# TensorE's loops over the column blocks of two-level products, written with four blocks a round

## The chip, the cores and the metric

The kernel runs on one core of one Trainium2 chip. The metric is the device time of one execution in microseconds (us). A smaller number is better.

## The reference

A recurrent cell (GRU) runs over 64 steps on a batch of 64 rows of 512 features. Its states go through a feed-forward block whose activations and weights are rounded to 8-bit floats, and the result is added to the input.

```python
def cell(h, x):                      # 64 steps, batch 64, D = 512
    gi = x @ W_ih + b_ih             # [64, 1536]
    gh = h @ W_hh + b_hh
    r = sigmoid(i_r + h_r)
    z = sigmoid(i_z + h_z)
    n = tanh(i_n + r * h_n)
    return (1.0 - z) * n + z * h

xf = states.reshape(4096, 512)
qx, sx, sc = reorder_quantize(xf, up_reorder_index)       # rounded to float8 e4m3
g = qlinear(qx, sx, sc, w_gate)[:, down_reorder_index]    # [4096, 1408]
u = qlinear(qx, sx, sc, w_up)[:, down_reorder_index]
t = silu(g) * u
y = qlinear(*reorder_quantize(t, down_reorder_index), w_down)
out = x + y
```

The first steps of the recurrence have to be very accurate, since an error in them changes the 8-bit rounding of everything that follows. The kernel therefore computes the gates of the first six steps from products cut into exact pieces.

## The kernel before

The work has three parts in order of time. First the recurrent weights and the first operands are cut into pieces of float16 and written out to DRAM (`w_rows`, `pieces`). Then come the exact steps t = 0 to 5 (`EXACT = 6`). Then one loop runs the remaining steps, with the feed-forward block on tiles of 128 rows in their shadow, and a short tail finishes the last tiles.

The change is in the exact steps. There a product of a state (or an input row) with a weight matrix is a sum over the contraction index k, which is 512 long and is cut into `NBK = 32` column blocks of `BK = 16`. `m` says which product it is: 0 for the input's, 1 for the state's. `u` is the half of the gate columns. The running sums `run[m][u]` stay in four PSUM banks over all 32 blocks.

Two kinds of chain exist. Steps t = 0 and t = 1 (`FINE = 2`) use the two-level chain, `pair_chain(t)` (line 1168), which does both products side by side. The other products use `sum_chain(t, m)` (line 1243), whose loop body has four blocks and which the change leaves alone. TensorE's program calls `pair_chain(0)`, a sum chain, `pair_chain(1)`, and then only sum chains, from line 1348 on.

In the two-level chain one `term(m, kk)` (line 1185) stands for one k. It has 8 small matmuls of whole parts (`add_whole`, line 1173), 8 of low parts (`add_low`, line 1181) and 8 more of whole parts, each of 64 rows by 32 columns on 384 columns. Every matmul has its own weight load, a separate instruction. A block of one m is 16 terms, so 384 matmuls and 384 weight loads. The loop at line 1195 (`pe.Fori(0, NBK)`) has one block of each m as its body, 768 matmuls and 768 weight loads, and runs 32 rounds. The Python loops over m, kk, u and j are written out in the program; only the `Fori` is a loop that the engine itself runs, with a branch back at the end of each round.

Before each block of one m TensorE waits for six things (lines 1203 to 1209). They are the two bases that VectorE (`next_base`, line 1420) and ScalarE (`bases`, line 1067) copy out of the running sum of the block before (`base_v`, `base_a`), the low weights (`w_in`), the whole weights (`whole_in`), and the one-hot operands that GpSimd makes (`hot_ok`, line 959). The weights are loaded by the SP queue (`load`, line 860) into one buffer for each m. The thresholds are the loop's index times a step, plus a constant, worked out in registers (`compute_val`).

SP, GpSimd and ScalarE run their own loops over the same blocks with `pair_blocks` (line 809), one block of both m a round. VectorE's `chain_bases` (line 1504) is written out in full. None of these is touched.

Of the kernel before, what the change touches and what calls it, by code (L numbers as in the profile page):

```python
# [41 lines left out]
BK = 16  # L42
BUFS = 4
PAIR = 2
SK = 8
W3, WX, W1, W2, W0, W00 = range(6)
W_KINDS = 6
# [34 lines left out]
def build(nc, x, cond, w_ih, w_hh, b_ih, b_hh, w_gate, w_up, w_down, up_idx, dn_idx, out):  # L82
# [14 lines left out]
    with ctx:  # L97
        def sb(name, shape, dt=F32):
            return ctx.enter_context(nc.sbuf_tensor(name, shape, dt))
# [37 lines left out]

        WHOLE_W, WHOLE_HOT = PAIR * 4 * (G3 // 4) // 2, PAIR * 2 * BK * B // 2
        second_shared = sb("second_shared", [P, WHOLE_W + WHOLE_HOT])
# [18 lines left out]
        NBK = D // BK  # L158
        SUBS = BK // SK
        UC = G3 // 2 // 2  # L160
# [3 lines left out]
        WHOLE_KINDS = len(WHOLE_ROWS)  # L164
        LOW_SEL = B - SK
        WHOLE_SEL = (WHOLE_KINDS - 1) * SK

        with ExitStack() as ex:
            def esb(name, shape, dt=F32):
                return ex.enter_context(nc.sbuf_tensor(name, shape, dt))  # L170

            w_rows = nc.dram_tensor("w_rows", [2 * NBK, SUBS * W_KINDS * SK, G3], F16, kind="Internal").ap()
            scale = esb("scale", [P, OPERANDS])
            unscale = esb("unscale", [P, 2])
            low_mask = esb("low_mask", [P, BK], F16)
            sum_mask = esb("sum_mask", [P, SK], F16)
            sum_scale = esb("sum_scale", [P, SK])
            whole_mask = esb("whole_mask", [P, 2, BK], F16)
# [170 lines left out]
            with ExitStack() as sx:  # L349
                def ssb(name, shape, dt=F32):  # L350
                    return sx.enter_context(nc.sbuf_tensor(name, shape, dt))

                def ssem(name):
                    return sx.enter_context(nc.semaphore(name))
# [295 lines left out]
            with ExitStack() as sx:  # L650
# [7 lines left out]
                low_hot = ssb("low_hot", [P, BUFS, BK, B], F16)  # L658
                whole_w = second_shared[:, 0:WHOLE_W].bitcast(F16).rearrange("p (m h q c) -> p m h q c", m=PAIR, h=2, q=2)
                whole_hot = second_shared[:, WHOLE_W:].bitcast(F16).rearrange("p (m s k b) -> p m s k b", m=PAIR, s=2, k=BK)  # L660
                state = ssb("state", [P, HALF])
# [58 lines left out]
                w_in = [ssem(f"w_in{b}") for b in range(BUFS)]  # L720
                whole_in = [ssem(f"whole_in{b}") for b in range(PAIR)]
                whole_ok = ssem("whole_ok")
                hot_ok = ssem("hot_ok")
                run_ok = [ssem("run_ok0"), ssem("run_ok1")]
                base_v = [ssem("base_v0"), ssem("base_v1")]
                base_a = [ssem("base_a0"), ssem("base_a1")]
# [16 lines left out]
                LOADED = 16 * 4  # L743
                WHOLE_LOADED = 16 * 2 * SUBS * 2

                def stage_of(t, m):

                    return next(n for n, stage in enumerate(STAGES) if (t, m) in stage)

                def first_block(n):  # L750

                    return sum(NBK * len(stage) for stage in STAGES[:n])

                def block_no(t, m, c):

                    n = stage_of(t, m)
                    return first_block(n) + (2 * c + m if len(STAGES[n]) == 2 else c)

                def fine_no(t, m, c):

                    return 2 * NBK * t + 2 * c + m
# [30 lines left out]
                def loaded_before(n, buf):  # L792

                    return sum(NBK * LOADED if len(stage) == 2 else NBK // BUFS * LOADED
                               for stage in STAGES[:n] if len(stage) == 1 or buf < PAIR)

                def emptied(t, m, c):

                    return block_no(t, m, c) + BUFS + 1 - (PAIR if len(STAGES[stage_of(t, m)]) == 2 else BUFS)

# [19 lines left out]
                with nc.Block() as block:  # L820
# [339 lines left out]
                    def _(pe):  # L1160
# [7 lines left out]
                        def pair_chain(t):  # L1168
                            rows = [slice(u * B, (u + 1) * B) for u in range(2)]

                            def add_whole(m, u, sign, kk):
                                for j in range(4):
                                    last = nc.tensor.matmul(run[m][u][j * Q:(j + 1) * Q, :], whole_hot[rows[u], m, sign, kk, j % 2 * Q:(j % 2 + 1) * Q],  # L1173
                                                            whole_w[rows[u], m, j // 2, j % 2, :],
                                                            start=False, stop=True, skip_group_check=True)
                                return last

                            def add_low(m, u, kk):
                                for j in range(4):
                                    at = (kk // SK * 2 + j // 2) * UC  # L1180
                                    nc.tensor.matmul(run[m][u][j * Q:(j + 1) * Q, :], low_hot[rows[u], m, kk, j % 2 * Q:(j % 2 + 1) * Q],  # L1181
                                                     low_w[rows[u], m, at:at + UC],
                                                     start=False, stop=True, skip_group_check=True)

                            def term(m, kk):
                                for u in range(2):
                                    add_whole(m, u, 1, kk)
                                for u in range(2):
                                    add_low(m, u, kk)
                                for u in range(2):  # L1190
                                    last = add_whole(m, u, 0, kk)
                                    if kk == BK - 1:
                                        last.then_inc(run_ok[u], 1)

                            with pe.Fori(0, NBK) as c:
                                for m in range(2):
                                    based = c * 2 + (fine_no(t, m, 0) + 1)
                                    w_ready = c * LOADED + (loaded_before(stage_of(t, m), m) + LOADED)
                                    whole_ready = c * WHOLE_LOADED + (t * NBK + 1) * WHOLE_LOADED
                                    hot_ready = c * 2 + (block_no(t, m, 0) + 2)  # L1200
                                    for value in (based, w_ready, whole_ready, hot_ready):
                                        pe.compute_val(value)
                                    for u in range(2):
                                        pe.wait_ge(base_v[u], fine_no(t, m, 0) + 1)
                                        pe.wait_ge(base_v[u], based)
                                        pe.wait_ge(base_a[u], based)
                                    pe.wait_ge(w_in[m], w_ready)
                                    pe.wait_ge(whole_in[m], whole_ready)
                                    pe.wait_ge(hot_ok, hot_ready)
                                    for kk in range(BK):  # L1210
                                        term(m, kk)

                        def turn_pair(tile):

# [133 lines left out]
                        for t in range(FINE):  # L1348
                            if t > 0:
                                pick(t)  # L1350
                            for m in range(2):
                                need(pe, gates_ok[m], (X_ORDER.index(t) if m == 0 else t) * 2)
                                clear(t, m)
                            pair_chain(t)
                            pe.wait_ge(gates_ok[0], 2 * X_ORDER.index(t) + 2)
                            clear(t + FINE, 0)
                            sum_chain(t + FINE, 0, turn_behind(t + 1, NBK - BUFS))
# [1076 lines left out]
```

## Time and profile before

| | |
|---|---|
| median of 3 runs | 2822.06 us (2819.82 to 2827.29) |
| the profiled execution, its own time | 2824.27 us |
| its span, first to last instruction | 2822.4 us |
| mean granted TensorE clock | 0.966 of full speed |
| TensorE (PE) busy | 2535.3 us, 90% |
| VectorE busy | 1681.7 us, 60% |
| GpSimd (POOL) busy | 1246.9 us, 44% |
| ScalarE busy | 1140.3 us, 40% |
| two-level chain of t = 0 | 146.93 to 685.23 us |
| two-level chain of t = 1 | 783.72 to 1318.81 us |

PE is TensorE. The two chains that the change touches fill 538 and 535 us of the span. A busy figure of TensorE adds up matmuls that overlap, so for a rate one takes the start times in the timeline. "issue" as the releaser of an idle stretch means that the engine waited for no semaphore that the profile shows. [...]

### The profile page before, as it was taken

How to read it: one execution, taken by the hardware profiler on the slowest of the kernel's cores; microseconds unless marked ns; L12 is line 12 of the kernel's file. 1: busy time of each engine (PE TensorE's matmuls, PEld its weight loads, DVE VectorE, ACT ScalarE, POOL GpSimd, SP SyncE). 2: the span in 40 equal slices, each digit the busy share in tenths (PEclk: the TensorE clock that was granted, in tenths of full speed). 3: DMA queues.
4: the chain of work that ended last, by engine and by line, in shares of the span. 5: the costliest groups of instructions: out<-in, count | busy, mean ns of one | idle time of the engine just before them, and what ended most of it. 6: DMA issues, size and time to landing. Idle time of an engine off the chain costs nothing. (4 is left out here: it accounts for less than half of the span.)

```text
span 2822.4 us, 154118 instructions
## 1 busy us (share of the span) xinstructions
PE 2535.3 (90%) x67445; PEld 1639.7 (58%) x67445; DVE 1681.7 (60%) x3398; ACT 1140.3 (40%) x2317; POOL 1246.9 (44%) x613
## 2 busy tenths in 40 slices
PE   2088999999989999999999999999996999999995
PEld 1066777777767877777676564655642444444442
DVE  8852222224822222224846889867592888888887
ACT  1322222225822222225702333323233777777774
POOL 0156666664146666665062360714501233333334
PEclk8599999999999999999999999999998999999998
DMA  6833222224622222225665353443532233332322
GB/s 196 242 86 82 71 73 72 70 75 102 150 66 74 71 72 75 71 72 132 189 144 137 101 153 114 130 155 102 160 107 94 71 96 87 87 95 80 96 63 55
DMA packets 234856, 293.95 MB, mean 104 GB/s; under 512 B 69581, under 2 KB 194023, under 8 KB 233895
## 3 DMA queue, kind: packets, MB, share of 16 engines
q1 hardware_dynamic: 212743, 240.84, 31.8%
q10 hardware_dynamic: 18304, 36.19, 3.7%
q0 software_dynamic: 3680, 15.21, 1.9%
q8 instruction: 81, 1.33, 0.2%
q14 instruction: 48, 0.39, 0.0%
HBM read 231.61 MB, written 60.45 MB: 103 GB/s over the span
## 5 line engine op out<-in xcount | busy, mean ns | idle before, releaser
L1173 PE MATMUL psum<-second_shared 64*32 64x384 f16 x32768 | 1026.3, 324 | 48.4 <-issue 27.7
L1181 PE MATMUL psum<-low_w,low_hot 64*32 64x384 f16 x16384 | 818.7, 324 | 8.8 <-issue 8.8
L1424 DVE TENSOR_SCALAR second_shared<-psum 32x384 f16<-32x384 f32 x496 | 272.2, 549 | 754.3 <-PE psum L1173 747.1
L1173 PEld LDWEIGHTS psum<-second_shared 64*32 64x32 f16 x32768 | 594.5, 93 | 208.3 <-issue 81.0
L974 POOL TENSOR_TENSOR low_hot<-first_shared,sum_mask 128x1024 f16<-128x1024 f16 x256 | 500.6, 1956 | 419.8 <-ACT first_shared L1064 231.2
L968 POOL TENSOR_TENSOR second_shared<-first_shared,whole_mask 128x2048 f16<-128x2048 f16 x128 | 462.3, 3612 | 440.7 <-PE psum L1173 351.9
L1073 ACT ACTIVATE second_shared<-psum 32x384 f16<-32x384 f32 x496 | 239.4, 483 | 807.4 <-PE psum L1173 801.4
L1263 PE MATMUL psum<-low_w,low_hot 64*64 64x384 f16 x12288 | 519.0, 327 | 15.9 <-POOL low_hot L974 9.9
L1263 PEld LDWEIGHTS psum<-low_w,low_hot 64*64 64x64 f16 x12288 | 375.4, 108 | 152.4 <-POOL low_hot L974 10.9
L1181 PEld LDWEIGHTS psum<-low_w,low_hot 64*32 64x32 f16 x16384 | 316.0, 93 | 68.5 <-issue 11.2
L2054 PE MATMUL psum<-first_shared,hT 128*64 128x256 f32 (+1 forms) x1856 | 313.5, 490 | 0.0
L329 PE MATMUL psum<-w_x,x_cols 128*64 128x512 f32 (+1 forms) x1856 | 306.3, 487 | 6.8 <-ACT psum L294 6.8
L2249 POOL TENSOR_TENSOR store<-store 128x512 f32<-128x512 f32 (+1 forms) x96 | 156.2, 1655 | 317.3 <-ACT store L2170 317.2
L2054 PEld LDWEIGHTS psum<-first_shared,hT 128*64 128x64 f32 x1856 | 128.6, 137 | 180.3 <-issue 155.2
L329 PEld LDWEIGHTS psum<-w_x,x_cols 128*64 128x64 f32 x1856 | 132.2, 137 | 172.0 <-issue 143.8
L2075 PE MATMUL psum<-quantised,store 128*128 128x512 f16 (+1 forms) x768 | 170.8, 366 | 15.4 <-ACT store L2156 8.2
L1092 ACT ACTIVATE low_hot<-first_shared,sum_scale 128x128 f16 x512 | 156.6, 389 | 24.5 <-POOL low_hot L974 8.1
L2075 PEld LDWEIGHTS psum<-quantised,store 128*128 128x128 f16 x768 | 69.4, 99 | 93.7 <-issue 16.9
L308 ACT ACTIVATE x_out<-psum 128x512 f32<-128x512 f32 x58 | 34.6, 597 | 192.6 <-PE psum L329 192.6
L2255 POOL TENSOR_TENSOR store<-store 128x512 f32<-128x512 f32 x32 | 40.7, 1273 | 109.0 <-DVE store L2339 107.9
L2095 PE MATMUL psum<-quantised,store 128*128 128x512 f16 x352 | 85.2, 393 | 2.4 <-ACT store L2163 2.4
L1518 DVE SCALAR_TENSOR_TENSOR ex_gates_h<-psum,unscale,bias 128x384 f32<-128x384 f32 x12 | 6.9, 613 | 122.0 <-PE psum L1263 108.4
(290 smaller groups left out, 2643.4 us busy)
## 6 DMA issues: line engine op xcount, KB each, us to landing
low_w<-w_rows SPq DMA_DIRECT2D x384, 144.0 KB
low_w<-w_rows SPq DMA_DIRECT2D x256, 120.0 KB
second_shared<-w_rows SPq DMA_DIRECT2D x1024, 24.0 KB, 1.8
x_gates<-x_out ACTq DMA_DIRECT2D x58, 384.0 KB, 2.4
xg<-x_gates SPq DMA_DIRECT2D x58, 384.0 KB, 3.2
low_w<-w_rows SPq DMA_DIRECT2D x256, 72.0 KB
low_w<-w_rows SPq DMA_DIRECT2D x384, 48.0 KB
w_rows<-quantised SPq DMA_DIRECT2D x24, 384.0 KB, 4.3
```

Source lines behind the costliest of these rows:

```text
L329: last = nc.tensor.matmul(banks[1][n % 2][part][half * B:(half + 1) * B, :], lhs, parts(w, k, half)[part], start=False, stop=True, skip_gr ...
L968: nc.gpsimd.tensor_tensor(whole_hot[:, buf].rearrange("p s k c -> p (s k) c"), whole_a[:, m, bass.ds(c, 1), :].to_broadcast([P, 2 * BK, B] ...
L974: nc.gpsimd.tensor_tensor(low_hot[:, buf].rearrange("p (s k) b -> p s k b", s=SUBS), low_a[:, slot, bass.ds(c, 1), :, :].rearrange("p a s ...
L1073: last = nc.scalar.activation(whole_w[u * B:u * B + Q, m, 1, bq, :], run[m][u][(2 + bq) * Q:(3 + bq) * Q, :], ACT.Copy, scale=1.0 / HIGH_ONE)
L1092: last = nc.scalar.activation(low_hot[:, buf, k::SK, :], low_a[:, ROWS_X2, bass.ds(c, 1), :, :].rearrange("p a s b -> p (a s) b"), ACT.Cop ...
L1173: last = nc.tensor.matmul(run[m][u][j * Q:(j + 1) * Q, :], whole_hot[rows[u], m, sign, kk, j % 2 * Q:(j % 2 + 1) * Q], whole_w[rows[u], m, ...
L1181: nc.tensor.matmul(run[m][u][j * Q:(j + 1) * Q, :], low_hot[rows[u], m, kk, j % 2 * Q:(j % 2 + 1) * Q], low_w[rows[u], m, at:at + UC], sta ...
L1263: last = nc.tensor.matmul(run[m][u][half * B:(half + 1) * B, :], low_hot[own, buf, kk, :], low_w[own, buf, at:at + UC], start=False, stop= ...
L1424: last = nc.vector.tensor_scalar(whole_w[u * B:u * B + Q, m, 0, bq, :], run[m][u][bq * Q:(bq + 1) * Q, :], 1.0 / HIGH_ONE, None, ALU.mult)
L2054: last = nc.tensor.matmul(dst, lhs, w, start=False, stop=True, skip_group_check=True)
L2075: last = nc.tensor.matmul(dst[:, 0:w], qhT[:, k, :], qgu[:, k, base + o:base + o + w], start=k == 0, stop=k == KD - 1)
L2249: nc.gpsimd.tensor_tensor(t_t[:, s], u_t[:, s], silu_t[:, s], ALU.mult).then_inc(t_ok, 1)
```

## The change

The loop runs over groups of `ROUND_BLOCKS = 4` blocks, 8 rounds instead of 32, and the four blocks of a group are written out one after another in its body. The thresholds follow: the loop's index is multiplied by four times the old step, and the block's place j in the group goes into the constant. Each block still has the same waits and the same 384 matmuls for each m, in the same order.

```diff
+ROUND_BLOCKS = 4
...
-                            with pe.Fori(0, NBK) as c:
-                                for m in range(2):
-                                    based = c * 2 + (fine_no(t, m, 0) + 1)
-                                    w_ready = c * LOADED + (loaded_before(stage_of(t, m), m) + LOADED)
-                                    whole_ready = c * WHOLE_LOADED + (t * NBK + 1) * WHOLE_LOADED
-                                    hot_ready = c * 2 + (block_no(t, m, 0) + 2)
-                                    for value in (based, w_ready, whole_ready, hot_ready):
-                                        pe.compute_val(value)
...
-                                    for kk in range(BK):
-                                        term(m, kk)
+                            with pe.Fori(0, NBK // ROUND_BLOCKS) as n:
+                                for j in range(ROUND_BLOCKS):
+                                    for m in range(2):
+                                        based = n * (2 * ROUND_BLOCKS) + (fine_no(t, m, j) + 1)
+                                        w_ready = n * (ROUND_BLOCKS * LOADED) + (loaded_before(stage_of(t, m), m) + (j + 1) * LOADED)
+                                        whole_ready = n * (ROUND_BLOCKS * WHOLE_LOADED) + (t * NBK + j + 1) * WHOLE_LOADED
+                                        hot_ready = n * (2 * ROUND_BLOCKS) + (block_no(t, m, j) + 2)
+                                        for value in (based, w_ready, whole_ready, hot_ready):
+                                            pe.compute_val(value)
...
+                                        for kk in range(BK):
+                                            term(m, kk)
```

## Rows read from the trace of the kernel before

**Rows 1.** The page: each engine's busy time, share of the span, instructions.

```profile
PE 2535.3 (90%) x67445; PEld 1639.7 (58%) x67445; DVE 1681.7 (60%) x3398; ACT 1140.3 (40%) x2317; POOL 1246.9 (44%) x613
```

**Rows 2.** Who waited for whom, 171 to 685 us: total us, times, longest.

```profile
ACT second_shared L1073 <- PE psum L1173: 381.3, 60, 16.0
DVE second_shared L1424 <- PE psum L1173: 364.8, 60, 15.7
PE psum L1173 <- issue: 12.2, 28, 0.5
PE psum L1173 <- DMA second_shared<-w_rows: 9.1, 2, 8.6
```

**Rows 3.** TensorE's timeline: start, us, count, [idle before]; two terms of 24 matmuls.

```profile
408.08 0.36 PE L1181 MATMUL psum<-low_w,low_hot 64*32 64x384 f16 x8
...
408.57 0.36 PE L1181 MATMUL psum<-low_w,low_hot 64*32 64x384 f16 x8
```

**Rows 4.** The same timeline, the first matmuls behind two loop edges.

```profile
407.92 0.36 PE L1173 MATMUL psum<-second_shared 64*32 64x384 f16 x8 [0.45 <-issue]
...
424.27 0.36 PE L1173 MATMUL psum<-second_shared 64*32 64x384 f16 x8 [0.45 <-issue]
```

**Rows 5.** The timeline where each chain begins and where its successor begins.

```profile
146.93 0.52 PE L1173 MATMUL psum<-second_shared 64*32 64x384 f16 x8 [8.19 <-DMA second_shared<-w_rows]
...
685.23 0.50 PE L1166 MATMUL psum<-zero_row,zeros 128*128 128x384 f16 x2
...
783.72 0.36 PE L1173 MATMUL psum<-second_shared 64*32 64x384 f16 x8 [2.68 <-DVE second_shared L1418]
...
1318.81 0.50 PE L1166 MATMUL psum<-zero_row,zeros 128*128 128x384 f16 x2
```

**Rows 6.** The timeline in the first round: two of four stops; the last in chain two.

```profile
157.08 0.34 PE L1181 MATMUL psum<-low_w,low_hot 64*32 64x384 f16 x4 [0.65 <-issue]
...
161.28 0.51 PE L1173 MATMUL psum<-second_shared 64*32 64x384 f16 x14 [1.00 <-issue]
...
809.19 0.51 PE L1173 MATMUL psum<-second_shared 64*32 64x384 f16 x12 [1.21 <-issue]
```

**Rows 7.** Between these stretches: us, PE busy (matmuls), PEclk, DMA share, GB/s.

```profile
157.06:161.26 4.20, 3.12 (x126) 1.00 0.23 62
161.26:164.99 3.73, 2.79 (x128) 1.00 0.37 90
164.99:168.45 3.46, 2.79 (x128) 1.00 0.05 12
805.17:809.17 4.00, 2.79 (x128) 1.00 0.32 76
```

**Rows 8.** Instruction queue (packets, MB): span; 150-170; each chain; 1398-1405 us.

```profile
q8 instruction: 81, 1.33, 0.2%
...
q8 instruction: 5, 0.08, 1.6%
...
q8 instruction: 6, 0.10, 0.1%
...
q8 instruction: 1, 0.02, 1.0%
```

**Rows 9.** All DMA queues from 200 to 689 us.

```profile
q1 hardware_dynamic: 43897, 36.79, 29.2%
q14 instruction: 4, 0.03, 0.0%
```

**Rows 10.** The timeline at two longer idle stretches, and what follows them.

```profile
793.14 0.50 PE L1181 MATMUL psum<-low_w,low_hot 64*32 64x384 f16 x1 [6.47 <-issue]
...
1404.02 5.33 PE L1263 MATMUL psum<-low_w,low_hot 64*64 64x384 f16 x64 [3.18 <-issue]
```

**Rows 11.** The stretches behind these two, columns as in rows 7.

```profile
793.20:798.90 5.70, 5.70 (x152) 0.50 0.02 6
1404.10:1409.20 5.10, 5.10 (x64) 0.50 1.05 327
```

More of the change, by code:

```diff
@@ L1193, in term @@
                                         last.then_inc(run_ok[u], 1)
-                            with pe.Fori(0, NBK) as c:
-                                for m in range(2):
-                                    based = c * 2 + (fine_no(t, m, 0) + 1)
-                                    w_ready = c * LOADED + (loaded_before(stage_of(t, m), m) + LOADED)
-                                    whole_ready = c * WHOLE_LOADED + (t * NBK + 1) * WHOLE_LOADED
-                                    hot_ready = c * 2 + (block_no(t, m, 0) + 2)
-                                    for value in (based, w_ready, whole_ready, hot_ready):
-                                        pe.compute_val(value)
[L1203 to L1209, printed above, removed]
-                                    for kk in range(BK):
-                                        term(m, kk)
@@ new lines, in pair_chain @@
+                            with pe.Fori(0, NBK // ROUND_BLOCKS) as n:
[7 more added lines that the diff above has]
+                                            pe.compute_val(value)
+                                        for u in range(2):
+                                            pe.wait_ge(base_v[u], fine_no(t, m, 0) + 1)
+                                            pe.wait_ge(base_v[u], based)
+                                            pe.wait_ge(base_a[u], based)
+                                        pe.wait_ge(w_in[m], w_ready)
+                                        pe.wait_ge(whole_in[m], whole_ready)
+                                        pe.wait_ge(hot_ok, hot_ready)
+                                        for kk in range(BK):
+                                            term(m, kk)
```

## The prediction, made before the changed kernel was run

> **What bounds the kernel now.** I read the page's busy shares first. TensorE is busy for 90% of the span and the next engine, VectorE, for 60% [rows 1]. That is an average, so I asked for the waits inside the first two-level chain [rows 2]. The reader is to see the direction of the arrows there: ScalarE and VectorE each wait for TensorE 60 times, for 381 and 365 us, while TensorE waits 12.2 us for "issue" and 9.1 us for data. The chain runs at TensorE's own pace, and what it gains or loses goes one for one into the end.
>
> Then the timeline, for the pace. Two terms of 24 matmuls start 0.49 us apart [rows 3], so a matmul with its weight load takes 20.3 ns, and a round starts every 424.27 - 407.92 = 16.35 us [rows 4]. 768 matmuls need 15.6 us of it; the idle stretch at the loop's edge is 0.45 us, and the rest (0.3 us) is the edge's modelled end and the step between the two m. Two chains take 538.3 and 535.1 us [rows 5], 1073.4 us together.
>
> Last I looked at how the first round differs from the later ones, because that is where a program's code is new to the engine. In the first chain's first round TensorE stops four times, for 0.65 to 1.00 us, and in the second chain's for up to 1.21 us, each time with "issue" as releaser, in the middle of a term [rows 6]. No wait stands in the code at those places. Between two such stops lie 126 to 128 matmuls each time [rows 7], with their weight loads 256 instructions. The instruction queue q8 moves 81 packets with 1.33 MB in the whole span, 16 KB each, and 5 of them land between 150 and 170 us [rows 8]. So code comes in pages of 256 instructions (64 bytes each), and the stops are waits for the next page. They come 4.20, 3.73, 3.46 and 4.00 us apart, mean 3.85 us, where 128 matmuls need 128 x 20.3 ns = 2.60 us. A page that isn't there costs 1.25 us even though it is asked for ahead of its use.
>
> From the second round on there are no such stops. q8 does not appear at all between 200 and 689 us [rows 9], and each chain as a whole has 6 of its packets [rows 8]. The present body is 1536 instructions of matmuls and weight loads plus a few of control, 6.0 pages. It is fetched once and stays for 32 rounds.
>
> **The change part by part.**
>
> *Loop edges.* Of 31 edges in a chain 24 go, 48 in both. At 0.45 us each this is 21.6 us. It is the most that the edges can give, and it comes only if TensorE's pace stays 20.3 ns.
>
> *The thresholds.* The same registers are worked out and the same waits made for each block, from constants that differ. Now they stand between matmuls at the step from m = 0 to m = 1, where they leave no idle stretch over 0.3 us in the timeline. I cost the new ones at nothing; 48 loop edges turn into such steps, and at 0.1 us each, if nothing hid them, both chains would give back 5 us.
>
> *The body's size.* It becomes 4 x 2 x 384 = 3072 matmuls and 3072 weight loads, 24 pages, and with some ten control instructions for each of eight blocks 24.3 pages. The trace shows that 6 to 7 pages can stay; it shows no loop of this size. If the code store holds fewer than 25 pages and the oldest goes first, then by the time of the branch back the first page is gone, and so is each next one when it is wanted. Every round then runs like the first round does now.
>
> [...]
>
> *The price of a page.* The shortest interval seen is 3.46 us and the longest 4.20 us [rows 7]. I take the mean, 3.85 us. The interval does not depend on what TensorE does with the page, as long as it needs less than that. 24.3 pages are 93.6 us, and a round starts and ends inside a page, which costs half a page's work more, 1.3 us (estimate). That is 94.9 us, against 4 x 16.35 = 65.4 us for the same four blocks now.
>
> *The branch back.* Its target is no longer there, and what was asked for ahead is the page behind the loop. The trace has two longer "issue" stretches, 6.47 and 3.18 us [rows 10], the second with a q8 packet in it [rows 8]. I take the middle, 4.8 us, and keep 3.2 and 6.5 as ends. [...] One edge then costs 6.0 us, and a chain has 7 of them.
>
> *The sum.* A chain is 8 x 94.9 + 7 x 6.0 = 801 us, two are 1602 us. The entry into the second chain keeps its 6.47 us stop and the slow clock after it, about 7 us above what the model has, and the first chain starts at the low clock, 1 us: 1610 us. Before it was 1073 us. The difference is +537 us. The 8.6 us wait for weights in the first chain [rows 2] is hidden behind this and is not added again. The other engines have slack now and get more: two of them wait 365 us and more already [rows 2]. What follows the chains starts later and is itself unchanged. 2824.3 + 537 = 3361 us for an execution like the profiled one, which stood 2.2 us above the median; I say 3359 us.
>
> *Bounds.* With 3.46 us a page the sum is 152 us lower, with 4.20 us it is 136 us higher (24.3 x 16 pages). The edges move it by 14 x 1.6 = 23 us either way.
>
> **The rivals.**
>
> *The large body stays.* For it: no loop in the trace shows a limit, only that 6 pages fit. Against it: nothing either, except that 25 pages are four times as much. Then only the first round is slow, with 24 stops of 1.25 us, 30 us in place of 5 us for the four now, and 24 edges fewer give back 10.8 us. That is +14 us a chain and +28 us for both, so 2850 us.
>
> *Pages come in time, and this side is faster.* In a long straight run the fetch might get more than one page ahead, so that a page is there within the 2.60 us in which the one before it is used up; the branch's target would have to be kept too. It decides from that point on: with pages under 2.60 us and an edge under 21.6 / 14 = 1.5 us, the time falls below the present one, at best by 21.6 us, to 2801 us. Against it stand four intervals of 3.46 to 4.20 us in a straight run [rows 7], one of them with DMA engines 0.05 busy, so the fetch is not slow for lack of bandwidth. [...] If pages come in time but the branch misses, 14 edges of 6 us make it 2885 us.
>
> *The clock falls for good.* With 2.60 us of work in 3.85 us TensorE might lose its upper level in more than the stretch behind an edge. For it: both longer stops brought it down. Against it: through the short stops it stayed at 1.00 [rows 7]. [...]
>
> *Part of the body stays.* If the store doesn't drop the oldest page first, up to 7 pages survive in 14 rounds, 7 x 14 x 1.25 = -122 us, so 3237 us.
>
> **How the numbers follow.** The forecast, all pages anew in every round, gets 0.76. Part stays: 0.07. The clock falls for good: 0.06. The large body stays, or pages come in time with a miss at the branch: 0.07 together. Pages in time and edges cheap: 0.04. The range reaches from 3190 to 3540 us; it holds the forecast with its page prices and the case of a part that stays, and leaves out some 0.18. What can be told from no change is 0.3%, 8.5 us. Faster by more than that is 0.04, the same 0.01, slower 0.95.
>
> **What would show it.** q8 should have some 25 packets in each of 16 rounds, about 400 in place of 12, so close to 470 for the whole span. The timeline should show "issue" stops of 0.7 to 1.3 us about every 128 matmuls in all rounds, and one of 3 us or more before each of the 14 branch targets, with PEclk at 0.5 behind it. The first chain should last about 800 us. The rate between stops should stay 20.3 ns a matmul; VectorE, ScalarE and GpSimd should wait longer for TensorE and do the same work. I am wrong if q8 still has some 50 packets in the chains or fewer, if the interval between stops in later rounds isn't near 3.85 us, or if TensorE now waits for bases, weights or one-hots.

## The result: 17% slower, because a round's code no longer stays in TensorE's store

| | before | after |
|---|---|---|
| median | 2822.73 us (4 runs, 2819.82 to 2827.29) | 3301.93 us (4 runs, 3289.1 to 3305.55) |
| ratio | | 1.169, 95% interval 1.1665 to 1.1715 |
| profiled execution / its span | 2824.27 / 2822.4 us | 3289.1 / 3287.3 us |
| first chain | 538.3 us | 763.5 us |
| second chain | 535.1 us | 772.8 us |

The forecast was 3359 us with a range from 3190 to 3540. The time lies 57 us under the forecast and inside the range.

The page after, in this order: each engine's busy time, share of the span and instructions [rows 1], the instruction queue with its packets and MB [rows 8], and two of its costliest groups (busy and mean ns, then the idle time before them and its releaser):

```profile
PE 2641.4 (80%) x67445; PEld 1581.8 (48%) x67445; DVE 1681.9 (51%) x3398; ACT 1140.8 (35%) x2317; POOL 1244.1 (38%) x613
...
q8 instruction: 467, 7.65, 1.0%
...
L1174 PE MATMUL psum<-second_shared 64*32 64x384 f16 x32768 | 1112.8, 330 | 295.3 <-issue 280.8
L1182 PE MATMUL psum<-low_w,low_hot 64*32 64x384 f16 x16384 | 907.9, 330 | 117.4 <-issue 117.2
```

The work is the same: 67445 matmuls, 3398 VectorE instructions, 2317 and 613. What is new is 386 more instruction packets (467 in place of 81) and 398 us of idle TensorE that no semaphore ends, where these two groups had 36.5 (27.7 and 8.8). TensorE's busy figure rose by 106 us although no matmul was added. A matmul's modelled end lies some 0.3 us behind its start, mostly beside the next ones; at each of some 380 stops nothing lies beside it, which would be about that much (an estimate).

The timeline of TensorE about the first branch back, then three stops in a late round of the second chain (start, us, count, [idle before]); it answers to [rows 4, 6, 10]:

```profile
240.46 0.51 PE L1174 MATMUL psum<-second_shared 64*32 64x384 f16 x13 [0.93 <-issue]
...
244.82 0.35 PE L1174 MATMUL psum<-second_shared 64*32 64x384 f16 x8 [3.52 <-issue]
...
252.17 0.34 PE L1174 MATMUL psum<-second_shared 64*32 64x384 f16 x4 [0.45 <-issue]
...
1228.72 0.34 PE L1182 MATMUL psum<-low_w,low_hot 64*32 64x384 f16 x3 [0.95 <-issue]
...
1232.69 0.51 PE L1174 MATMUL psum<-second_shared 64*32 64x384 f16 x13 [0.76 <-issue]
...
1236.44 0.35 PE L1174 MATMUL psum<-second_shared 64*32 64x384 f16 x5 [0.95 <-issue]
```

Stretches of the same timeline, columns as in [rows 7]: between stops, one whole round of each chain, and the 4 and 3 us behind the first branch:

```profile
1228.74:1232.69 3.95, 3.10 (x126) 1.00 0.21 60
1232.71:1236.44 3.73, 2.78 (x130) 1.00 0.32 83
244.90:339.40 94.50, 70.60 (x3080) 0.97 0.25 65
1108.50:1205.90 97.40, 70.73 (x3080) 0.97 0.19 53
244.90:248.90 4.00, 4.00 (x120) 0.57 0.35 91
249.00:252.00 3.00, 2.72 (x132) 1.00 0.41 87
```

The stops that only the first round had before are now in every round, with the same 126 to 130 matmuls between them. The two rounds shown, of four blocks each, take 94.5 and 97.4 us, where four blocks took 65.4. The instruction queue in the first whole chain, and in one round of it (339 to 434 us):

```profile
q8 instruction: 198, 3.24, 1.8%
...
q8 instruction: 25, 0.41, 1.8%
```

The trace records every instruction of TensorE, also register arithmetic, waits and branches: between two branches back 3072 weight loads, 3072 matmuls and 43 others, 6187 in all or 24.2 pages of 256. The first round's stops lie behind 372, 498, 626 and 754 matmuls in the first chain and behind 376, 501, 629 and 757 in the second. Of the others 6 stand ahead of a round's first matmul and 5 at the next block step, so the first chain's stops lie behind 6 + 2 x 372 = 750, 11 + 2 x 498 = 1007, 1263 and 1519 instructions, 256 apart to about one. By them the body begins 239 and 246 instructions ahead of a page's end and touches 25 pages. A round fetches 25.

Not all pages cost the same. Of the next two stretches, each from one stop to the next, the first holds the step from one block to the next, with its register arithmetic and its waits, and the second does not:

```profile
312.27:316.48 4.21, 2.93 (x125) 1.00 0.22 57
319.93:323.39 3.46, 2.79 (x129) 1.00 0.11 26
```

Over both chains 105 such stretches with a block step last 4.15 us in the mean and 225 without one 3.74 us; together 3.87 us. The other engines only wait longer (171 to 911 us; it answers to [rows 2]):

```profile
ACT second_shared L1074 <- PE psum L1174: 598.7, 60, 12.8
DVE second_shared L1426 <- PE psum L1174: 583.3, 61, 12.5
...
PE psum L1174 <- issue: 131.0, 118, 3.8
```

### The profile page after: what moved, and what is told of

Same layout as the page of the kernel before. It is cut to its first block and busy times, and to the rows that moved or that the text cites. A ratio compares the mean times of both kernels' runs of the same rounds, so it can differ in the third digit from the quotient of the medians.

```text
span 3287.3 us, 153974 instructions
## 1 busy us (share of the span) xinstructions
PE 2641.4 (80%) x67445; PEld 1581.8 (48%) x67445; DVE 1681.9 (51%) x3398; ACT 1140.8 (35%) x2317; POOL 1244.1 (38%) x613
## 5 line engine op out<-in xcount | busy, mean ns | idle before, releaser
L1174 PE MATMUL psum<-second_shared 64*32 64x384 f16 x32768 | 1112.8, 330 | 295.3 <-issue 280.8
L1182 PE MATMUL psum<-low_w,low_hot 64*32 64x384 f16 x16384 | 907.9, 330 | 117.4 <-issue 117.2
L1174 PEld LDWEIGHTS psum<-second_shared 64*32 64x32 f16 x32768 | 606.5, 94 | 562.6 <-issue 413.8
L1182 PEld LDWEIGHTS psum<-low_w,low_hot 64*32 64x32 f16 x16384 | 350.9, 94 | 232.4 <-issue 160.9
L2335 DVE SCALAR_TENSOR_TENSOR q<-grid,val 128x1408 f16<-128x1408 bf16 x32 | 74.9, 2342 | 0.0
```

## The experiments

Throughout, "pages touched" is counted in the traces, in the same way: a round's length is the number of TensorE's instructions recorded between two branches back, and the stops of a chain's first round show where its pages end, to about one instruction. In the kernel before a round has 768 weight loads, 768 matmuls and 13 others, 1549 in all. Its first chain stops behind 372, 498, 626 and 754 matmuls and its second behind 135, 516 and 644: the loops begin 239 and 20 instructions ahead of a page's end and touch 7 pages each. The first chains of e_two, e_ten, e_seven and the padded loops stop behind the same 372, 498 and 626. e_pad96, e_pad320, e_pad96_moved, e_pad96_eight and e_short were run once each.

**Half the size: two blocks a round (e_two).**

```diff
-ROUND_BLOCKS = 4
+ROUND_BLOCKS = 2
```

> Two blocks a round instead of four: a body of 12.2 pages of 256 instructions, 16 rounds, half as many blocks written out. Theory (the body is larger than the code store, and each round fetches every page it touches, one at a time, every 3.87 us): 13 pages a round, 16 x 13 x 3.87 = 805 us a chain where the changed kernel has 763 and 773, some 416 to 450 instruction packets of q8 in the two chains; about 3370 us, so slower than four blocks a round. Rival A (the cost grows with the blocks written out, by the thresholds and waits between matmuls): half the loss or less, about 3060 us. Rival B (a body of 12 pages still fits): about 2835 us and q8 near 100 in the whole span.

Measured: 3405.24 us, ratio 1.2078 (1.2055 to 1.2100). It is slower than four blocks a round, as the theory had it and rivals A and B not. The two chains take 801 and 847 us. Their instruction packets, first chain and second:

```profile
q8 instruction: 206, 3.38, 1.8%
...
q8 instruction: 222, 3.64, 1.8%
```

A round has 3095 instructions. The first loop stops behind 372, 498 and 626 matmuls and touches 13 pages; the second stops behind 511, 639 and 767, so it begins 10 instructions ahead of a page's end and touches 14. 16 x 13 = 208 and 16 x 14 = 224: the packets count the pages touched, less two in each chain. The second chain is 45 us longer with the same instructions in its loop. In the changed kernel, where both loops touch 25 pages, the second is only 9 us longer, so most of the 45 us comes from where the loop happens to lie.

**No loop at all (e_all).**

```diff
-                            with pe.Fori(0, NBK // ROUND_BLOCKS) as n:
-                                for j in range(ROUND_BLOCKS):
+                            n = 0
+                            if True:
+                                for j in range(ROUND_BLOCKS):      # ROUND_BLOCKS = 32
...
-                                        for value in (based, w_ready, whole_ready, hot_ready):
-                                            pe.compute_val(value)
```

> All 32 blocks written out, no loop and no branch in the two chains, thresholds as constants. Theory (pages come one at a time every 3.87 us, branch or not): 194 pages a chain, 752 us, so about 3270 us, 30 us under four blocks a round, with stops of about 1.3 us at every 128 matmuls to the end. Rival C (it is the taken branch that breaks the fetch, a straight run is hidden): no stops, the 0.45 us edges gone too, about 2795 us. Rival A (cost of thresholds worked out in registers): there are none here, so it would be at or below 2822 us.

Measured: 3218.62 us, ratio 1.1403 (1.1374 to 1.1432). Two chains (columns as before), the packets of the first, and two stops in the middle of it:

```profile
146.70:880.90 734.20, 546.60 (x24568) 0.99 0.24 59
979.90:1711.50 731.60, 548.85 (x24569) 0.99 0.23 59
```

```profile
q8 instruction: 192, 3.15, 1.8%
```

```profile
600.11 0.36 PE L1174 MATMUL psum<-second_shared 64*32 64x384 f16 x8 [0.97 <-issue]
603.59 0.36 PE L1182 MATMUL psum<-low_w,low_hot 64*32 64x384 f16 x8 [0.69 <-issue]
```

There is no branch, no register and no repeated page in this code, and the stops are all there: rivals A and C fall. A page comes every 3.8 us (734.2 / 192) in straight code, over 190 pages long. No more than one is fetched ahead: behind the stop that ends at 600.11 us one packet starts, at 601.25 us, it lands at 602.32 us, and the next starts at 605.22 us, behind the stop that ends at 603.59 us. It is 83 us faster than the changed kernel, more than the 30 us that I expected. By the profiled chains it is 70 us (1536 against 1466). Two things are gone here at once, the 14 branches back and the thresholds worked out in registers. The stretches from stop to stop tell them apart: with a block step they last 3.89 us here against 4.15 us in the changed kernel, without one 3.77 against 3.74 us. So some 30 us (112 steps of 0.26 us) are the register arithmetic with its waits, and 40 us are left for the branches, 2.9 us each (estimates). The first chain's mean granted clock was 0.99, with 2.6 us of work in each 3.8 us: the short stops did not bring it down.

**Size alone, the loop otherwise as before (e_pad96, e_pad320).** Into the kernel before, not the changed one:

```diff
+PAD = 96                                       # 320 in e_pad320
...
+                            def pad():
+                                for n in range(PAD // 4):
+                                    for j in range(4):
+                                        nc.tensor.matmul(run[1][n % 2][j * Q:(j + 1) * Q, :], zeros[rows[n % 2], 0:Q],
+                                                         low_w[rows[n % 2], 1, 0:UC],
+                                                         start=False, stop=True, skip_group_check=True)
...
+                                    if m == 1:
+                                        pad()
                                     for kk in range(BK):
                                         term(m, kk)
```

> The kernel before (one block a round, 32 rounds) with 96 matmuls of zero weights and their weight loads added in each round, ahead of the block of m = 1: 192 instructions more, a body of 6.8 pages in place of 6.05. Both theories, if a body of 6.8 pages fits: 96 x 20.3 ns = 1.95 us a round, +125 us, 2949 us, q8 stays near 81. If the store holds no more than the 7 pages that the loop touched before and this body touches 8: every page anew, 32 x 8 x 3.87 = 991 us a chain, about 3730 us, and q8 near 590.

> The kernel before with 320 such pairs in each round: 640 instructions more, a body of 8.55 pages, nothing else of the change (one block a round, the same loop, the same thresholds). Theory (size against a store of about 8 pages): every round fetches its 9 or 10 pages, 32 x 9.5 x 3.87 = 1176 us a chain, about 4100 us, q8 near 680. Rival A (blocks written out, thresholds) and rival B (bodies of up to 25 pages would fit but for something else in the change): only the added work, 320 x 20.3 ns = 6.5 us a round, +416 us, 3240 us, q8 near 85.

e_pad320 took 3987.99 us: 1131 and 1102 us a chain and 318 packets in each, 10 a round where its body of 2189 instructions touches 9 pages (the second chain's first stops lie behind 452, 580 and 708 matmuls). One block a round and the thresholds of before, and all of the loss and more is there. Size alone does it, and rivals A and B of that run fall.

e_pad96 took 3334.61 us and split. Its two chains have the same loop of 1741 instructions, and yet (columns as before, then the packets of each):

```profile
148.00:747.50 599.50, 576.60 (x27641) 0.99 0.26 68
848.00:1827.30 979.30, 690.70 (x27644) 0.86 0.18 46
```

```profile
q8 instruction: 6, 0.10, 0.1%
q8 instruction: 285, 4.67, 2.2%
```

The first chain costs what the added matmuls cost (+61 us; 32 x 1.95 = 62), the second 380 us more than that. The first loop stops behind 372, 498, 626 and 754 matmuls, as before, and touches 7 pages. The second stops behind 295, 420, 548, 676 and 804, the added ones counted in, so it begins 84 instructions ahead of a page's end and touches 8. It fetches 9 a round (285 packets in 32 rounds), one more than it touches.

**Moving that loop within its page (e_pad96_moved).**

```diff
+AHEAD_OF_LOOP = 58
...
+                            if t == 1:
+                                for _ in range(AHEAD_OF_LOOP):
+                                    nc.tensor.matmul(run[0][0][0:Q, :], zeros[rows[0], 0:Q], zero_row[rows[0], :],
+                                                     start=False, stop=True, skip_group_check=True)
                             with pe.Fori(0, NBK) as c:
```

> The kernel with 96 pairs added in each round, and 58 matmuls of zero weights (116 instructions) ahead of the loop of the second chain, so that its body of 1741 instructions begins 231 instead of 91 instructions ahead of a page's end... by the theory it then touches 7 pages instead of 8, and the second chain falls from 979 us to the first one's 600 us: about 2950 us, q8 near 85. Rival D (length alone, 6.8 pages): no change, about 3335 us and q8 near 362. Rival E (it was the DMA traffic or the state of the second chain): no change either.

Measured: 2948.73 us, 1.3 us from the expectation. (This loop stops behind 365, 490, 618 and 746 of its matmuls. By the count above the two places are 84 and 224 instructions ahead of a page's end, not 91 and 231; the pages touched are the same.) The second chain and its packets:

```profile
852.70:1443.20 590.50, 572.41 (x27646) 1.00 0.25 66
```

```profile
q8 instruction: 6, 0.10, 0.1%
```

58 more matmuls, outside the loop, made the kernel 386 us faster. Length alone (rival D) and the second chain's traffic (rival E) are out.

**Breaking the kernel before by its place alone (e_ten, e_seven).** The same lines with 10 and with 7 in place of 58, and no padding in the loop.

> The kernel before with nothing but ten matmuls of zero weights (20 instructions, 0.2 us) ahead of the loop of the second chain. Theory (what decides is how many pages of 256 instructions a loop touches, 7 at most): by the page stops of the kernel before, the second chain's loop begins 27 instructions ahead of a page's end and is 1549 instructions long, so it touches 7 pages; with 20 more ahead of it it begins 7 ahead of that end and touches 8. The second chain then fetches 9 pages a round as the one with 96 pairs added did, about 33 us a round where 16.35 us are now: 1050 us in place of 535, so about 3330 us, q8 near 360. The first chain stays at 538 us. Rival D (the store is a matter of the body's length alone, 6.05 pages fit): 2822 us, q8 81. Rival A likewise 2822 us.

Measured: 2823.45 us, ratio 1.0002 (0.9985 to 1.0019). No effect. My count of 27 instructions ahead of the page's end, read from the order of records in the trace, was off: the registers' instructions are recorded ahead of matmuls that still queue (the branch of the kernel before at 406.95 us, ahead of the round's last 8 matmuls at 407.11 us). By the stops the loop began 20 ahead of the end, so ten pairs put it exactly on a page, with 7 touched; it now stops behind 125, 506 and 634 of its matmuls. The run decided nothing.

> As the kernel with ten zero matmuls ahead of the second chain's loop, with seven. Counted in the compiled program, with 12 instructions ahead of it (what the stops of the two first chains give), the second loop of the kernel before begins 20 instructions ahead of a page's end, with ten it begins exactly at a page, and with seven 6 ahead of the end: its 1549 instructions then touch 8 pages, the last of them for 7 instructions. Theory (7 pages fit, 8 do not): the second chain fetches 8 pages a round, 32 x 8 x 3.8 = 973 us in place of 535, about 3260 us in all, q8 near 330, the first chain 538 us as before. Rival D (the ten showed that place does not matter, only length does): 2823 us, q8 81.

Measured: 2826.89 us, ratio 1.0018 (1.0005 to 1.0031), 6 packets in the second chain. This loop stops behind 128, 509, 637 and 765 of its matmuls, so it does touch 8 pages, with 6 instructions in the first and 7 in the last, and it stayed. My "7 fit and 8 do not" was wrong. What e_pad96 had and this one has not is a ninth page, fetched behind the loop: it leaves its last page after 7 instructions, e_pad96 after 121.

**Eight pages with a short last part (e_pad96_eight).** e_pad96_moved with 78 in place of 58.

> The kernel with 96 pairs added in each round, with 78 zero matmuls ahead of the second chain's loop. Its body of 1741 instructions then touches 8 pages, as the one that fell into fetching did, but with 184 instructions in the first and 21 in the last page, where that one had 84 and 121. Theory, mended after the kernel with seven zero matmuls kept its 8 pages: the store holds 8 pages, and what broke the loop was a ninth, the page behind the loop, which is asked for when TensorE works long enough in the last page (121 instructions, 1.2 us, but not 7 or 56). With 21 instructions in the last page the branch comes first, the 8 pages stay: 2950 us, q8 near 83. Rival H (8 touched pages are too many, and the seven were kept by some chance of a few instructions): fetching in every round, about 3335 us, q8 near 362.

Measured: 3143.82 us, halfway between the theory's 2950 and rival H's 3335. The rounds of its second chain alternate (columns as before), and the packets of the second of them follow; in the first (880.6 to 898.8 us) q8 does not appear. The loop stops behind 345, 470, 598, 726 and 854 of its matmuls in its first round, so it begins 184 instructions ahead of a page's end and touches 8:

```profile
880.60:898.90 18.30, 17.71 (x864) 1.00 0.23 65
898.90:929.50 30.60, 20.77 (x887) 0.94 0.16 43
929.50:947.80 18.30, 17.71 (x864) 1.00 0.23 65
947.80:978.40 30.60, 21.66 (x889) 0.89 0.17 43
```

```profile
q1 hardware_dynamic: 1368, 1.18, 14.1%
q8 instruction: 9, 0.15, 2.3%
```

A round that touches 8 pages with not one fetch shows that 8 fit, 8 x 256 = 2048 instructions. Rival H is out. At that round's end two packets start within 1.3 us, around the branch (899.2 to 900.5 us):

```profile
q8 instruction: 2, 0.03, 14.8%
```

The reading that fits is this: the page behind the loop is asked for after all and takes the place of the loop's first page, which is then asked for too, and the whole round is fetched, 9 packets with the one behind. In that round the last page comes late, TensorE gets to the branch without asking for the page behind, and the 8 are complete again. By this reading it is 8 pages, and the one behind the loop counts as soon as it is asked for. How many instructions in the last page are still safe stays open: 7 were, 21 were in every second round, 121 never. The kernel before asks for its page behind too: its first loop has some 30 instructions in its seventh page, and one more packet lands at the end of the second round (between 185 and 200 us). There it is the eighth page and does no harm.

**Four blocks a round in a body that fits (e_short).** In the changed kernel:

```diff
-                                        for kk in range(BK):
+                                        for kk in range(BK - TERMS, BK):     # TERMS = 4
                                             term(m, kk)
```

> Four blocks a round as in the changed kernel, but with only the last 4 of the 16 terms of each block; the other 12 terms are left out, so TensorE does a quarter of the two chains' work. The body is 1579 instructions, 7 pages touched in both chains, with the same 8 blocks written out, the same thresholds, waits and 8 rounds as the changed kernel. Theory: it fits, so q8 is near 81 for the span and there are no page stops after the first round; the chains run at GpSimd's pace, 64 x 5.6 = 356 us each, about 2465 us in all. Rival A (written-out blocks and thresholds cost the time): TensorE has idle stretches with no semaphore behind them in every round, some 117 + 280 us as in the changed kernel or a quarter of it, and q8 stays high.

Measured: 2554.95 us. What TensorE waits for in the first chain from 180 us on, and the packets of the whole span:

```profile
PE psum L1175 <- DMA second_shared<-w_rows: 133.2, 45, 15.6
PE psum L1175 <- DVE second_shared L1427: 29.9, 13, 2.5
PE psum L1175 <- POOL low_hot L976: 7.1, 1, 7.1
```

```profile
q8 instruction: 81, 1.33, 0.2%
```

The body has 1579 instructions. The same written-out blocks, thresholds and edges, and no stretch of "issue" in this window: rival A is out as the cause of the stops. It does not show that the thresholds cost nothing, for TensorE has slack here (it waits 59 times for others), and that would hide some 0.3 us a block. The 90 us above my 2465 come from the pace of the chains, 412 and 386 us; it was set mostly by the loads of the weights, not by GpSimd.

**The fetch without the data's traffic (e_light).**

```diff
+                                if small:                       # from the third block on, t < 2
+                                    for row, kind, kinds in LOW_LOADS:
+                                        at = part * B + row * SK
+                                        sp.dma_start(low_w[at:at + 1, buf, 0:UC], own[0, kind * SK:kind * SK + 1, 0:UC]).then_inc(w_in[buf], 16)
...
+                                    continue
```

> The changed kernel (four blocks a round), where from the third block on each load of weights in the two chains moves one row of 768 bytes in place of its whole piece, the same number of DMAs with the same counts; the weights of those blocks are therefore left out. It takes the data traffic out of the way of the page fetches. Theory: the interval of the pages is 3.46 us where nothing delays them, and 3.74 us and more where a data burst does (mean 3.87 us now): the mean falls to about 3.5 us, 16 x 25 x 0.35 = 140 us, so about 3160 us. Rival G (the interval is the fetch's own latency, whatever the traffic): no change, 3300 us.

Measured: 3299.51 us, ratio 1.1696 (1.1660 to 1.1733), as the changed kernel. Its chains:

```profile
148.60:920.20 771.60, 567.42 (x24571) 0.97 0.07 16
1019.90:1790.30 770.40, 568.20 (x24574) 0.97 0.04 10
```

The share of the DMA engines fell from 0.22 to 0.07 and 0.04, and no page came sooner. My expectation was wrong and rival G right: the interval is the fetch's own, at either traffic. Only part of it is the packet's transfer: 198 packets took 1.8% of 16 engines' time over the first chain, in this kernel and in the changed one, which is 1.1 us a packet (estimate). What the other 2.7 us are isn't shown.

**Hiding the edge without a larger body (e_turned).** The one way in which the experiments promised a gain: the loop of before, turned so that the branch and the waits of m = 0 don't meet.

```diff
-                            with pe.Fori(0, NBK) as c:
-                                for m in range(2):
...
+                            head(0)                   # waits of m = 0, its terms 0 to 3
+                            with pe.Fori(0, NBK - 1) as c:
+                                rest(c)               # terms 4 to 15 of m = 0, waits and terms of m = 1
+                                head(c + 1)
+                            rest(NBK - 1)
```

> The kernel before with its loop turned round: 4 of the 16 terms of block m = 0 stand ahead of the loop, the loop has 31 rounds, and the rest of the last block stands behind it. The branch now falls between two terms, and the waits of block m = 0 no longer follow it at once. Theory: TensorE's queue hides the branch by itself and the waits by themselves, as it hides those of m = 1 now, so 31 x 0.45 us = 14 us a chain go; the copy of the body behind the loop is 6 pages of new code at 1.27 us a stop, 7.6 us more a chain. Net -13 us, 2809 us. The loop keeps its 1549 instructions and by my count touches 7 pages in both chains; if it touches 8, a chain is 500 us longer. Rival F (an edge costs its 0.45 us wherever it falls): +15 us, 2837 us.

Measured: 2827.03 us, ratio 1.0031 (1.0018 to 1.0044), 13 us hoped for and 5 us slower measured. The first chain's waits of TensorE, here and before:

```profile
PE psum L1174 <- DMA second_shared<-w_rows: 17.1, 2, 8.9
PE psum L1174 <- issue: 6.5, 8, 1.3
PE psum L1182 <- issue: 3.0, 3, 1.2
```

```profile
PE psum L1173 <- DMA second_shared<-w_rows: 17.3, 3, 8.6
PE psum L1173 <- issue: 14.7, 31, 1.0
PE psum L1181 <- issue: 1.3, 2, 0.7
```

The 31 idle stretches at the edges are gone, and most of what is left are stops for pages. But an edge's time did not go with its idle stretch. The places to look at are the steps from one group of matmuls to the next, 0.32 us where nothing stands between them (start, us, count):

```profile
401.16 0.76 PE L1174 MATMUL psum<-second_shared 64*32 64x384 f16 x16
401.73 0.36 PE L1182 MATMUL psum<-low_w,low_hot 64*32 64x384 f16 x8
...
411.39 0.58 PE L1174 MATMUL psum<-second_shared 64*32 64x384 f16 x16
411.78 0.36 PE L1182 MATMUL psum<-low_w,low_hot 64*32 64x384 f16 x8
...
417.30 0.76 PE L1174 MATMUL psum<-second_shared 64*32 64x384 f16 x16
```

The branch between two terms (411.39) adds 0.06 us, and a block's waits with their registers (401.16, and again at 409.20) add 0.25 us each. In the kernel before the edge adds 0.65 us (407.11 to 407.92 us, where 0.16 us is what 8 matmuls take, 407.92 to 408.08 us) and the other block step 0.12 us (415.55 to 415.99). A round therefore takes 417.30 - 401.16 = 16.14 us in place of 16.35: 0.2 us are gained of the 0.45 us hoped for, 6 us a chain. Rival F's full 0.45 us falls, but so does my theory that TensorE's queue hides the waits. The loss is as large: q8 has 11 packets in the first chain where it had 6, and five stops of 1.27 us are 6 us. The chains take 542.4 and 530.8 us, 1073.2 together, what they took before. Where the timed runs lose 5 us more isn't settled. None of these kernels that does the whole work beats the one before.

## Why the prediction was right, point by point

- **The bound.** Right. TensorE sets the pace of the chains, and the span grew by 465 us where the two chains grew by 463.
- **The edges as a gain of 21.6 us.** It never came into play. e_turned shows that the idle stretch is not the whole of an edge: with all 31 stretches gone a round was shorter by 0.2 us and not by 0.45, because the waits that then stand alone still cost 0.25 us, without an idle stretch in the trace.
- **The thresholds at nothing.** Wrong in itself, and it came out by luck. A page with a block step (nine waits, for seven semaphores and not six) lasts 4.15 us in the changed kernel and one without 3.74 us, 0.4 us on each of 112 steps, 48 of them new, where I had 0.1 us as the worst case. One of the four intervals from which I took the price of a page, the 4.20 us with 126 matmuls [rows 7], has such a step in it, and so have 105 of the 330 in the changed kernel, so the mean of 3.85 us already held most of the cost. With it falls my sentence that the interval does not depend on what TensorE does with the page. Why the fetch doesn't cover the step isn't shown.
- **The body does not stay.** Right in kind and in count. I forecast about 400 packets in the chains and close to 470 in all; they are 396 and 467. The rivals in which the body or a part of it stays are out with that count. The trace of the kernel before showed only that 6 to 7 pages stay; e_pad96_eight shows that 8 do, in a round of 18.3 us without a fetch.
- **Pages come in time.** Wrong, as forecast: e_all is the straight run that the rival asked for, and it stops at every page.
- **The clock falls for good.** At the 0.50 of [rows 11] 128 matmuls take 4.8 us (152 in 5.70 us), and all pages at that price would have made it some 3730 us (estimate). Out: PEclk was 0.97 in both whole rounds shown. Behind an edge it falls as I had it, to 0.57 over the first 4 us, but is back at 1.00 after 4 us rather than after 5.7.
- **The terms that were off.** The sum gave 1610 us for two chains; they took 1536, 74 us less. The price of a page was right: 3.87 us in the mean of 330 intervals between stops, for the forecast 3.85. Over 24.2 pages that is 93.5 us for the straight part of a round in place of 94.9. The difference is the 1.3 us that I charged for starting and ending inside a page, where nothing is lost because the fetch runs on through it; 16 rounds make 22 us of it. The mis-sized term is the edge. What the chains took beyond 16 x 93.5 us is 40 us, 2.9 us for each of 14 edges in place of 6.0, and e_all gives the same once the thresholds are taken off. That makes 44 us. The last 8 us are what I had added for the two chains' entries: they are in the 40 us already.

What an edge is made of also reads differently now. I had 4.8 us of idle and 1.2 us for the clock. No run shows the 1.2 us by itself: the runs show 2.9 us for a whole edge, with the clock at 0.57 over the 4 us behind the first. All 14 edges have an idle stretch of 3.4 to 3.9 us. There are 25 packets a round for 25 pages touched, so the target's page is one fetch of the 25 and not one on top of them: TensorE leaves the last page after 29 matmuls, some 60 instructions, and the page behind it is not fetched (from 241 to 244.7 us q8 has one packet, the target's). This one fetch has no work beside it, and so its idle stretch is 3.52 us and not the 0.7 to 1.3 us of other pages. Part of it comes back: at the clock of 0.57 TensorE is slower than the fetch (120 matmuls in 4.00 us, where a page of 128 comes every 3.8 us), and the 244 matmuls behind the first edge run without a stop until 252.17 us.

## What to carry to other kernels

In these runs a loop of TensorE cost nothing to fetch as long as the pages of 256 instructions that it touched, with the one behind it where that was asked for, were no more than 8 (6 packets a chain in the kernel before and in e_seven; 285 in e_pad96, with a ninth). Beyond that each page cost 3.8 us in every round, or its own work where that was more (as at the clock of 0.57 behind an edge). Count matmuls and their weight loads both before writing a loop's body out, and look at the instruction queue's packets per round: here it is the row that tells a code stall from other "issue" idle (467 packets where the kernel before has 81). Near the limit the place of the loop decided as well: 58 matmuls ahead of it gave back 386 us (e_pad96_moved).

## What the runs showed of the hardware that I had not expected

- The fetch of a page takes the same 3.8 us with DMA engines 0.04 or 0.22 busy (e_light and the changed kernel), though each packet moves only 16 KB. The packet itself is 1.1 us of it (estimate). With one page ahead at most it capped TensorE at 256 instructions in 3.8 us (e_all), 30 ns for a matmul and its weight load; these small ones need 20.3 ns [rows 3].
- The same loop of 1741 instructions took 599.5 us in one place and 979.3 us in another, in one execution (e_pad96).
- With exactly 8 pages and a short last part the loop alternated between a round of 18.3 us without a fetch and one of 30.6 us with 9 (e_pad96_eight).
